# Blocksparse attention in one fused layer: edge scores of four heads in one reduction, and another placing of the maxima chunks

## The chip, the cores and the metric

One core of one Trainium2 chip runs the whole kernel. The metric is device time in microseconds, from three runs of which the median counts. A profile of a further execution gives the rows below. TensorE multiplies matrices into PSUM, VectorE (DVE) reduces, ScalarE (ACT) takes exponentials and copies, GpSimd (POOL) masks and adds in SBUF, and SyncE (SP) issues the transfers.

## The reference

The layer is attention and a routed feed-forward layer, each between a layer norm and a second layer norm with a residual. The attention part is where the change lies:

```python
qkv = jnp.einsum('bsh,oh->bso', hidden_states, w_qkv) + b_qkv
...
q = _rope(q, cos, sin)
k = _rope(k, cos, sin)
...
mask = _blocksparse_mask(S)
scores = jnp.einsum('bqhd,bkhd->bhqk', q, k) * SM_SCALE
scores = jnp.where(mask[None, None], scores, jnp.finfo(scores.dtype).min)
probs = jax.nn.softmax(scores, axis=-1)
ctx = jnp.einsum('bhqk,bkhd->bqhd', probs, v).reshape(B, S, HIDDEN)
out = jnp.einsum('bsh,oh->bso', ctx, w_dense) + b_dense
```

There are 2 sequences of 2048 positions, 32 query heads of 32 columns, and 8 key/value heads, each shared by four query heads. The mask works on blocks of 64: query block i sees key block j if j <= i and either i - j < 16 or j + 1 is a multiple of 8 (a "vertical" block), with causality inside the blocks.

## The kernel before

Three stages follow one another: `project` (the first layer norm, queries, keys, values), `attend`, and `finish` (the dense matmul, the second norm, the feed-forward layer). All edits are in `attend` and in the functions that plan it.

`attend` works through 64 units. A unit is 512 queries of one key/value head of one sequence, with its four query heads; four units make a round (one head of one sequence), and there are 16 rounds. Units 0 to 3 of a round hold query tiles 0 to 3, 4 to 7, 8 to 11 and 12 to 15, each of 128 rows.

**Two passes over the scores.** The first pass finds the row maxima. TensorE multiplies one query tile of one head by up to 512 keys into a PSUM bank (a *chunk*, function `chunk`, lines 1091 to 1112; three banks `ps_m` taken in turn, two of which are named ps_d in the profile), and VectorE reduces that bank to one column of `part_max` (lines 1065 and 1068). `max_segments` lists the pieces of a tile: in units 2 and 3 one edge piece of 64 keys, which for tiles over 11 also gets the vertical block and so is 128 wide (line 1108), and two of 512. The diagonal piece, and an edge piece that only the first 64 rows see, go through a masked reduction (line 1065), the rest through a plain one. When a unit's chunks are done, VectorE reduces `part_max` to `neg_max` (line 1074), TensorE turns it into a row (line 1118), ScalarE copies that (line 984), and SP sends it into the 97th row of the queries, so that the second pass gets scores from which the maximum is already taken away.

**Phases.** The second pass goes phase by phase: a unit has 4, 8, 9 or 10 phases, written by hand in `PLAN`, 31 in a round. A phase holds one key block of 128 keys, in a few cases with a second piece. TensorE computes the scores of its four heads (line 1131, three banks `ps_s`), ScalarE takes the exponentials (line 1019), GpSimd masks (lines 930, 935), and TensorE weighs the values (line 1149). Sums of the exponentials are taken by GpSimd, which adds the phases (lines 950, 959; roles "first of the sum" and "added by GpSimd"), or, in phases with the role "summed by TensorE", by further matmuls with ones (line 1158).

**The order on TensorE** is fixed in the program. In step k it issues: the row that was placed there; then, head by head, the scores of phase k + 1, with the chunks placed in step k spread behind them; then the weighing of phase k, and its ones matmuls. `place_maxima` (line 597) chooses the step of each chunk: it adds up `phase_time` of the phases, sets due times for each unit's chunks (three phases ahead of its scores), and spreads the chunks, counted one by one, evenly along the hull of those points.

**ScalarE** copies the finished output (`out_o`) and sum (`out_sum`) of the unit before, at the first and third phase of a unit and ahead of that step's exponentials. **GpSimd** works in order too: in each step it adds phase k, then masks phase k + 1.

Of the kernel before, what the change touches and what calls it, by code (L numbers as in the profile page):

```python
# [31 lines left out]
P = 128  # L32
# [30 lines left out]
def max_segments(tile):  # L63


    end = (tile + 1) * P
    if tile < LT:
        start, pieces = 0, []
        while end - start > 0:
            width = (end - start) % 512 or 512  # L70
            pieces.append((start, width))
            start += width
        return pieces
    start = (tile - LT) * P + BLOCK
    return [(start, BLOCK)] + [(start + BLOCK + i * 512, 512) for i in range(2)]

# [34 lines left out]

def bank_width(tile, seg):

    width = max_segments(tile)[seg][1]
    return width + BLOCK if seg == 0 and has_vertical(tile) else width

# [473 lines left out]

def phase_time(pieces):

    return sum(4 * max(0.118, 0.00045 * (end - start)) + 0.0019 * (end - start) + 0.1
               for _, start, _, end in pieces) + 0.35


def place_maxima(phases, chunks):

    units = BATCH * GROUPS * UPB
    times, first_at = [], []  # L600
    for w in range(units):
        first_at.append(len(times))
        times += [phase_time([piece for pieces, _ in phase for piece in pieces]) for phase in phases[w % UPB]]
    began = [0.0, *itertools.accumulate(times)]
    count = [len(chunks[w % UPB]) for w in range(units)]
    done = [0, *itertools.accumulate(count)]
# [11 lines left out]
    at = lambda c: next(a[0] + (b[0] - a[0]) * (c - a[1]) / (b[1] - a[1])  # L618
                        for a, b in zip(hull, hull[1:]) if c <= b[1])

    prelude, slots, k = [], [[] for _ in times], 0
    for w in range(units):
        for c in range(count[w]):
            if done[w] + c + 1 <= hull[0][1]:
                prelude.append(("chunk", w, c))
            else:
                time = at(done[w] + c + 1)
# [3 lines left out]
        if done[w + 1] <= hull[0][1]:  # L631
# [30 lines left out]
def attend(nc, masks, ident, q_hi, q_lo, k_hi, k_lo, v_in, o_out, sum_out, w_dense, w_all, wd, wa, context):  # L662

    assert BATCH * GROUPS // 2 == KC
    PHASES = [phases_of(u) for u in range(UPB)]
    CHUNKS = [[(tl, h, c) for h in range(QPG) for tl in range(TPG)
               for c in range(len(max_segments(u * TPG + tl)))] for u in range(UPB)]
    UNITS = BATCH * GROUPS * UPB
# [33 lines left out]
    with ExitStack() as ctx:  # L702
# [10 lines left out]
        total = [sb(f"total{i}", [P, QPG, TG]) for i in range(2)]  # L713
        part_max = sb("part_max", [P, QPG * TPG, 3])
        neg_max = [sb(f"neg_max{i}", [P, QPG * TPG]) for i in range(2)]
# [6 lines left out]
        idn = context.ident  # L722
        mask_diag, mask_edge = sb("mask_diag", [P, 512]), sb("mask_edge", [P, 2 * BLOCK])
        masked = [sb(f"masked{i}", [P, 512], BF16) for i in range(2)]
# [11 lines left out]
        chunk_done = sem("chunk_done")  # L736
        reduced = sem("reduced")
        neg_done = sem("neg_done")
        rowt_done = sem("rowt_done")
# [53 lines left out]
        def _(sp):  # L793
# [51 lines left out]
            load_q(0)  # L845
            sp.dma_start(mask_diag[:], masks[:, 0:512]).then_inc(consts_in, 16)
            sp.dma_start(mask_edge[:], masks[:, 512:512 + 2 * BLOCK]).then_inc(consts_in, 16)
            sp.dma_start(idn[:], ident).then_inc(consts_in, 16)
# [129 lines left out]
        def _(act):  # L978
# [49 lines left out]
            for k, w in enumerate(unit_of):  # L1028
                if w > 0 and k == phase0[w]:
                    out_o(w - 1)  # L1030
                if w > 0 and k == phase0[w] + 2:
                    out_sum(w - 1)
# [13 lines left out]
        def _(dve):  # L1046
            dve.wait_ge(consts_in, 48)

            def maxima(w, c):

                if c == 0 and w > 0:
                    dve.wait_ge(neg_done, w)
                tl, h, seg = CHUNKS[w % UPB][c]
                tile = (w % UPB) * TPG + tl
                width = bank_width(tile, seg)
                diag = seg == len(max_segments(tile)) - 1
                edge = tile >= LT and seg == 0 and not edge_is_vertical(tile)
                into = part_max[:, h * TPG + tl, seg:seg + 1]
                bank = ps_m[number["chunk", w, c] % 3][:, 0:width]
                dve.wait_ge(chunk_done, chunk0[w] + c + 1)  # L1060
                if diag or edge:
                    if c >= 2:
                        dve.wait_ge(reduced, chunk0[w] + c - 1)
                    mask = mask_diag[:, 512 - width:512] if diag else mask_edge[:, 2 * BLOCK - width:2 * BLOCK]
                    dve.tensor_tensor_reduce(masked[c % 2][:, 0:width], bank, mask, 1.0, NEG,  # L1065
                                             ALU.add, ALU.max, into).then_inc(reduced, 1)
                else:
                    dve.reduce_max(into, bank, AX.X).then_inc(reduced, 1)  # L1068
                if c == len(CHUNKS[w % UPB]) - 1:
                    n_seg = len(max_segments((w % UPB) * TPG))  # L1070
                    dve.wait_ge(reduced, chunk0[w] + c + 1)
                    if w >= 2:
                        dve.wait_ge(row_done, w - 1)
                    dve.tensor_reduce(neg_max[w % 2][:], part_max[:, :, 0:n_seg], AX.X, ALU.max,
                                      negate=True).then_inc(neg_done, 1)
# [11 lines left out]
        def _(pe):  # L1087
            def chunk(w, c):


                tl, h, seg = CHUNKS[w % UPB][c]
                tile = (w % UPB) * TPG + tl
                start, width = max_segments(tile)[seg]
# [8 lines left out]
                lhs = qp[w % 4][0:3 * HD, h, tl * P:(tl + 1) * P]  # L1102
                if seg == 0 and has_vertical(tile):

                    vert = (VERT - 1) * BLOCK
                    step = start - vert
                    rhs = k[0:3 * HD, vert:vert + 2 * step].rearrange("p (a b) -> p a b", a=2)[:, :, 0:BLOCK]
                    mm = pe.matmul(bank[:, 0:2 * BLOCK], lhs, rhs, start=True, stop=True)
                else:
                    mm = pe.matmul(bank[:, 0:width], lhs, k[0:3 * HD, start:start + width],  # L1110
                                   start=True, stop=True)
                mm.then_inc(chunk_done, 1)
# [73 lines left out]

            pe.wait_ge(consts_in, 48)
            maxima(prelude)
# [4 lines left out]
            for k, w in enumerate(unit_of):  # L1193
# [451 lines left out]
```

## Time and profile before

| | us |
|---|---|
| median of three runs (3269.01 to 3277.35) | 3269.31 |
| the profiled execution | 3268.0 |
| its span, first to last instruction | 3266.3 |
| attention, from the first chunk to the last weighing | 1756.7 |
| the second and the fifteenth round | 107.2 and 107.0 |

In rows of the timeline the first number is the start in us from the beginning of the span, the second the length; in brackets stands how long the engine was idle before, and what ended that. PEld is TensorE's weight loading, which overlaps its matmuls. A matmul's row includes its way through the array, so rows overlap and the starts tell the pace. In rows of a stretch the length is followed by busy time and, in brackets, number of instructions of TensorE, its weight loads, VectorE, ScalarE and GpSimd, and then by the granted clock as a share of full speed, the DMA engines' mean busy share and GB/s.

### The profile page before, as it was taken

The numbers are of one execution on the slowest core, as the hardware profiler recorded it, in microseconds if no ns is written. First come the engines' busy times: TensorE is split into PE (matmuls) and PEld (weight loads), VectorE is DVE, ScalarE is ACT, GpSimd is POOL, SyncE is SP. The second block draws the span as 40 slices with busy tenths as digits, with TensorE's granted clock in tenths as the row PEclk, the third lists the DMA queues.
The fourth block names the chain that finished last, engine by engine and source line by source line (L and its number), as shares of the span: only waits on it lengthen the run. The fifth ranks groups of instructions, "written<-read, shape, count | busy, mean of one in ns | idle before, by whom it ended". The sixth has DMA issues, their size and how long they took to land. (4 is left out here: it accounts for less than half of the span.)

```text
span 3266.3 us, 52620 instructions
## 1 busy us (share of the span) xinstructions
PE 3136.1 (96%) x18656; PEld 2174.2 (67%) x18656; DVE 2073.7 (63%) x5630; ACT 1352.6 (41%) x3047; POOL 1735.2 (53%) x1059
## 2 busy tenths in 40 slices
PE   7999999799999999999999999999879999999997
PEld 5888888555555555555555555555469999988886
DVE  7677765566666666666666666666435555555554
ACT  3222222156666566656666666666611111111121
POOL 2222222258887787878787878788812222222221
PEclk9999999799999999999999999999989999999998
DMA  5333332413212222222122221231152332222221
GB/s 177 117 125 126 117 110 84 124 30 81 64 34 71 73 57 59 60 68 67 51 57 67 74 64 37 68 80 38 55 186 85 88 84 78 78 78 78 78 78 39
DMA packets 214054, 260.03 MB, mean 80 GB/s; under 512 B 48160, under 2 KB 131616, under 8 KB 213792
## 3 DMA queue, kind: packets, MB, share of 16 engines
q1 hardware_dynamic: 213792, 256.68, 27.2%
q8 instruction: 148, 2.42, 0.3%
q14 instruction: 114, 0.93, 0.1%
HBM read 165.85 MB, written 90.24 MB: 78 GB/s over the span
## 5 line engine op out<-in xcount | busy, mean ns | idle before, releaser
L1019 ACT ACTIVATE probs<-ps_s 128x512 f32<-128x512 f32 (+3 forms) x2368 | 954.9, 500 | 472.3 <-PE ps_s L1131 466.1
L959 POOL TENSOR_TENSOR total<-total,probs 128x2048 f32<-128x2048 f32 (+6 forms) x288 | 809.4, 2811 | 33.1 <-POOL total L959 2.7
L1131 PE MATMUL ps_s<-qp,kp 97*128 97x512 f32 (+3 forms) x2368 | 778.6, 378 | 7.9 <-ACT probs L1019 3.9
L1131 PEld LDWEIGHTS ps_s<-qp,kp 97*128 97x128 f32 x2368 | 423.8, 191 | 383.9 <-ACT probs L1019 176.0
L1065 DVE CUSTOM_DVE_ANT_0 masked<-ps_d,mask_diag 128x512 bf16<-128x512 f32 (+2 forms) x678 | 427.3, 635 | 207.8 <-PE ps_d L1110 203.7
L1110 PE MATMUL ps_d<-kp,qp 96*128 96x512 f32 (+3 forms) x1360 | 514.9, 386 | 29.7 <-DMA ident_sb<-ident_dram 16.6
L1149 PE MATMUL ps_o<-probs,v_a 128*32 128x512 f32 (+6 forms) x4736 | 481.5, 494 | 21.8 <-POOL probs L935 13.1
L1068 DVE TENSOR_REDUCE part_max<-ps_d 128x1 f32<-128x512 f32 (+4 forms) x606 | 344.4, 572 | 112.2 <-PE ps_d L1110 103.5
L1345 POOL TENSOR_TENSOR rstd<-var_eps,minus_half_f 128x1 f32<-128x1 f32 x96 | 52.9, 551 | 549.9 <-DVE var_eps L1417 549.9
L1110 PEld LDWEIGHTS ps_d<-kp,qp 96*128 96x128 f32 x1360 | 260.9, 193 | 110.7 <-DVE part_max L1065 41.7
L329 POOL TENSOR_TENSOR swapped<-swapped,cos_sin 128x512 f32<-128x512 f32 x80 | 128.9, 1611 | 351.4 <-DVE swapped L418 351.4
L950 POOL TENSOR_TENSOR total<-probs 128x1536 f32<-128x1536 f32 (+1 forms) x64 | 275.4, 4303 | 67.7 <-ACT probs L1019 64.9
L930 POOL TENSOR_SCALAR_AFFINE_SELECT probs<-probs 128x512 f32<-128x512 f32 x256 | 163.2, 637 | 257.8 <-ACT probs L1019 257.8
L1065 DVE CUSTOM_DVE_ANT_0 masked<-ps_m,mask_diag 128x512 bf16<-128x512 f32 (+3 forms) x346 | 220.1, 636 | 94.2 <-PE ps_m L1110 93.9
L1110 PE MATMUL ps_m<-kp,qp 96*128 96x512 f32 (+4 forms) x688 | 260.8, 379 | 6.5 <-DVE part_max L1068 1.4
L479 PE MATMUL ps_qk<-xt_hi,wqk_hi 128*128 128x512 f32 x640 | 257.0, 402 | 2.1 <-DVE xt_lo L393 1.4
L479 PE MATMUL ps_qk<-xt_hi,wqk_lo 128*128 128x512 f32 x640 | 255.0, 398 | 0.0
L479 PE MATMUL ps_qk<-xt_lo,wqk_hi 128*128 128x512 f32 x640 | 253.2, 396 | 0.0
L369 ACT ACTIVATE raw<-ps_qk,bqk 128x512 f32<-128x512 f32 x80 | 55.0, 687 | 394.8 <-PE ps_qk L479 388.5
L586 PE MATMUL ps_d<-wd_hi,ctx_hi 128*128 128x512 f32 x512 | 207.1, 405 | 10.4 <-DVE a_sb L1429 6.3
L586 PE MATMUL ps_d<-wd_hi,ctx_lo 128*128 128x512 f32 x512 | 203.7, 398 | 0.0
L586 PE MATMUL ps_d<-wd_lo,ctx_hi 128*128 128x512 f32 x512 | 201.6, 394 | 0.0
(131 smaller groups left out, 5172.5 us busy)
## 6 DMA issues: line engine op xcount, KB each, us to landing
qp<-q_hi SPq DMA_DIRECT2D x128, 256.0 KB, 3.8
xin<-x_dram SPq DMA_DIRECT2D x32, 512.0 KB, 4.0
q_hi<-hi SPq DMA_DIRECT2D x64, 256.0 KB, 2.0
q_lo<-lo SPq DMA_DIRECT2D x64, 256.0 KB, 2.4
qp<-q_lo SPq DMA_DIRECT2D x64, 256.0 KB, 4.5
o_all<-o_sb SPq DMA_DIRECT2D x64, 256.0 KB, 2.2
ctx_t<-o_all SPq DMA_DIRECT2D x32, 512.0 KB, 6.2
inv<-inv_sums SPq DMA_DIRECT2D x128, 128.0 KB, 5.9
```

What stands on the lines that cost most here:

```text
L329: pool.tensor_tensor(swapped[r % 2][:], swapped[r % 2][:], cos_sin[j][:, 1, :], ALU.mult).then_inc(sin_done, 1)
L479: mm = pe.matmul(ps_qk[(j * QK_TILES + r) % 4][:], w[:, k, r * P:(r + 1) * P], x_t[j][:, k, :], start=(k == 0 and part == 0), stop=(k == K ...
L586: mm = pe.matmul(bank, parts[x_part][:, k, :], weights[w_part][:, k, cols], start=(j == 0), stop=(last and j == 3 * KC - 1))
L930: pool.affine_select(out=p, in_=p, compare_op=ALU.is_ge, fill=0.0, base=0, pattern=[[0, QPG], [1, P]], channel_multiplier=-1).then_inc(fix ...
L950: pool.tensor_tensor(into[:, :, start:TG], probs[gs % 4][:, :, start:TG], probs[(gs + 1) % 4][:, :, start:TG], ALU.add).then_inc(added, 1)
L959: pool.tensor_tensor(into[:, :, start:end], into[:, :, start:end], probs[gs % 4][:, :, start:end], ALU.add).then_inc(added, 1)
L1019: last = act.activation(probs[gs % 4][:, h, start:end], ps_s[tile % 3][:, start:end], ACT.Exp)
L1065: dve.tensor_tensor_reduce(masked[c % 2][:, 0:width], bank, mask, 1.0, NEG, ALU.add, ALU.max, into).then_inc(reduced, 1)
L1068: dve.reduce_max(into, bank, AX.X).then_inc(reduced, 1)
L1110: mm = pe.matmul(bank[:, 0:width], lhs, k[0:3 * HD, start:start + width], start=True, stop=True)
L1131: mm = pe.matmul(ps_s[tile % 3][:, start:end], kp[w // UPB % 2][0:3 * HD + 1, key * P:(key + 1) * P], qp[w % 4][0:3 * HD + 1, h, start:end ...
L1149: mm = pe.matmul(ps_o[h * HD:(h + 1) * HD, start:end], v_sb[w // UPB % 2][:, key, :], probs[gs % 4][:, h, start:end], start=(gs == slot0[w ...
```

## The change

1. The edge piece is no longer a segment of each head's tile. `max_segments` gives the two pieces of 512 alone; a new kind of chunk (h is None) computes the edge blocks of all four heads of a tile with four short matmuls into one bank, and VectorE reduces it at once to 4 x 1 columns (unit 2: one block, bank 256 wide) or 4 x 2 (unit 3: two blocks, bank 512 wide). The mask of the edge block is gone; instead a memset per unit puts the mask value into `part_max` for rows 64 to 127 of the tiles whose edge is not vertical, before the final reduction, with a semaphore of its own (`edges_off`). A round has 120 chunks instead of 144. Chunks now go tile by tile, with the heads inside.
2. `phase_time` counts the columns of a phase twice where TensorE also sums it; `place_maxima` spreads chunks by `chunk_time`, which grows with the width, no longer by number.
3. In a step without a row, where the burst before (weighing and ones matmuls) has at least 1024 columns, chunks are issued ahead of each score, no longer behind it.
4. `out_o` and `out_sum` are issued behind the second of the four exponentials of their step.
5. The mask in DRAM is 512 columns wide, and one transfer of constants is dropped.

```diff
+    start = max(end - LT * P, 0)
+    first = (end - start) % 512 or 512
+    return [(start, first)] + [(at, 512) for at in range(start + first, end, 512)]
...
+def edge_blocks(unit):
+    tile = unit * TPG
+    return 0 if tile < LT else 1 + has_vertical(tile)
...
-def phase_time(pieces):
-    return sum(4 * max(0.118, 0.00045 * (end - start)) + 0.0019 * (end - start) + 0.1
-               for _, start, _, end in pieces) + 0.35
+def phase_time(pieces, role):
+    columns = sum(end - start for _, start, _, end in pieces)
+    scores = sum(4 * max(0.118, 0.00045 * (end - start)) for _, start, _, end in pieces)
+    return scores + 0.0017 * columns * (2 if role == WEIGHED else 1) + 0.35
+
+def chunk_time(unit, tl, h, seg):
+    width = QPG * BLOCK * edge_blocks(unit) if h is None else max_segments(unit * TPG + tl)[seg][1]
+    return 0.3 + 0.00104 * width
...
-    CHUNKS = [[(tl, h, c) for h in range(QPG) for tl in range(TPG)
-               for c in range(len(max_segments(u * TPG + tl)))] for u in range(UPB)]
+    CHUNKS = [[chunk for tl in range(TPG)
+               for chunk in (*((tl, h, c) for h in range(QPG) for c in range(len(max_segments(u * TPG + tl)))),
+                             *([(tl, None, 0)] if edge_blocks(u) else []))] for u in range(UPB)]
...
                     for h in range(QPG):
                         exponents(gs, h)
+                        if h == 1 and w > 0 and k == phase0[w]:
+                            out_o(w - 1)
+                        if h == 1 and w > 0 and k == phase0[w] + 2:
+                            out_sum(w - 1)
...
+                if h is None:
+                    dve.reduce_max(of_head[:, :, tl, n_seg:n_seg + n_edge],
+                                   bank[:, 0:QPG * n_edge * BLOCK].rearrange("p (h s k) -> p h s k", h=QPG, k=BLOCK),
+                                   AX.X).then_inc(reduced, 1)
...
+                    if n_edge:
+                        tiles = sum(not edge_is_vertical(u * TPG + t) for t in range(TPG))
+                        dve.memset(of_head[P // 2:P, :, 0:tiles, n_seg + n_edge - 1], NEG).then_inc(edges_off, 1)
+                        dve.wait_ge(edges_off, w // UPB * 2 + u - 1)
...
+                for h in range(QPG):
+                    if has_vertical(tile):
+                        step = edge - vert
+                        rhs = k[0:3 * HD, vert:vert + 2 * step].rearrange("p (a b) -> p a b", a=2)[:, :, 0:BLOCK]
+                        mm = pe.matmul(bank[:, h * 2 * BLOCK:(h + 1) * 2 * BLOCK], query(h), rhs, start=True, stop=True)
+                    else:
+                        mm = pe.matmul(bank[:, h * BLOCK:(h + 1) * BLOCK], query(h), k[0:3 * HD, edge:start],
+                                       start=True, stop=True)
...
+            def burst(k):
+                return sum((end - start) * (2 if slots[gs][3] == WEIGHED else 1)
+                           for gs in slots_in[k] for _, start, _, end in slots[gs][2])
...
+                ahead = not rows and (k == 0 or burst(k - 1) >= 2 * TG)
                 for n, (gs, h) in enumerate(tiles):
+                    if ahead:
+                        upto = n * len(some) // len(tiles) + 1
+                        maxima(some[done:upto])
                     scores(gs, h)
-                    upto = (n + 1) * len(some) // len(tiles)
-                    maxima(some[done:upto])
+                    if not ahead:
+                        upto = (n + 1) * len(some) // len(tiles)
+                        maxima(some[done:upto])
```

## Rows read from the trace of the kernel before

**Rows 1.** Busy time by engine, the attention stretch: length, then engines, clock, DMA.

```profile
618.70:2375.40 1756.70, 1705.96 (x11392) 924.22 (x11392) 1167.95 (x3779) 1049.52 (x2591) 1377.92 (x800) 0.98 0.23 60
```

**Rows 2.** The same for the first and the fifteenth round.

```profile
641.11:772.14 131.03, 127.55 (x744) 69.22 (x743) 90.67 (x296) 67.04 (x162) 84.71 (x49) 0.89 0.17 42
...
2164.37:2271.37 107.00, 104.71 (x714) 57.05 (x713) 72.43 (x237) 65.42 (x163) 85.89 (x50) 1.00 0.22 56
```

**Rows 3.** Timeline, unit 3 of the fifteenth round, scores and chunks of one phase.

```profile
2254.49 0.40 PE L1110 MATMUL ps_d<-kp,qp 96*128 96x512 f32 x1
...
2254.73 0.40 PE L1131 MATMUL ps_s<-qp,kp 97*128 97x512 f32 x1
...
2255.54 0.69 DVE L1068 TENSOR_REDUCE part_max<-ps_m 128x1 f32<-128x512 f32 x1
...
2255.91 0.19 PE L1110 MATMUL ps_d<-kp,qp 96*128 96x64 f32 x1
...
2256.29 0.49 PE L1110 MATMUL ps_m<-kp,qp 96*128 96x512 f32 x1 [0.19 <-DVE part_max L1068]
```

**Rows 4.** Line 1110 in the attention stretch: idle us and times, until.

```profile
  DVE part_max L1065: 63.2, 184
  DVE part_max L1068: 46.0, 168
```

**Rows 5.** The same line in the fifteenth round.

```profile
  DVE part_max L1065: 3.4, 10
  DVE part_max L1068: 2.6, 9
```

**Rows 6.** Timeline, unit 3: GpSimd's masks, and the weighing of phase 7.

```profile
2252.82 0.64 POOL L930 TENSOR_SCALAR_AFFINE_SELECT probs<-probs 128x512 f32<-128x512 f32 x1 [2.85 <-ACT probs L1019]
...
2258.20 1.91 POOL L935 TENSOR_SCALAR_AFFINE_SELECT probs<-probs 128x2048 f32<-128x2048 f32 x1
...
2260.17 1.07 PE L1149 MATMUL ps_o<-probs,v_a 128*32 128x512 f32 x8 [0.50 <-POOL probs L935]
```

**Rows 7.** Timeline: weighings in unit 0, and in unit 2 behind a mask.

```profile
2173.45 0.43 PE L1149 MATMUL ps_o<-probs,v_a 128*32 128x128 f32 x8 [0.53 <-POOL probs L930]
...
2225.97 0.41 POOL L935 TENSOR_SCALAR_AFFINE_SELECT probs<-probs 128x256 f32<-128x256 f32 x1
...
2226.53 0.80 PE L1149 MATMUL ps_o<-probs,v_a 128*32 128x256 f32 x11
```

**Rows 8.** VectorE's groups in the fifteenth round: busy us, mean ns.

```profile
L1068 DVE TENSOR_REDUCE part_max<-ps_d 128x1 f32<-128x512 f32 x23 | 15.8, 689 | 7.0 <-PE ps_d L1110 6.9
...
L1065 DVE DVE_READ_ACCUMULATOR2_ANT part_max<- 128x1 f32 x88 | 7.3, 83 | 0.0
...
L1065 DVE CUSTOM_DVE_ANT_0 masked<-ps_m,mask_edge 128x128 bf16<-128x128 f32 x11 | 3.2, 288 | 3.2 <-PE ps_m L1108 3.1
...
L1065 DVE CUSTOM_DVE_ANT_0 masked<-ps_d,mask_edge 128x64 bf16<-128x64 f32 x7 | 1.5, 221 | 1.6 <-PE ps_d L1110 1.6
...
L1068 DVE TENSOR_REDUCE part_max<-ps_d 128x1 f32<-128x256 f32 x3 | 1.3, 419 | 0.0
```

**Rows 9.** Timeline: short matmuls of TensorE, and what follows them.

```profile
2178.10 0.19 PE L1110 MATMUL ps_d<-kp,qp 96*128 96x64 f32 x1
...
2178.44 0.39 PE L1110 MATMUL ps_m<-kp,qp 96*128 96x512 f32 x1
...
2195.39 0.27 PE L1108 MATMUL ps_m<-kp,qp 96*128 96x128 f32 x1
...
2195.61 0.45 PE L1110 MATMUL ps_d<-kp,qp 96*128 96x512 f32 x1
```

**Rows 10.** Waits in the fifteenth round: us in total, times, longest.

```profile
PEld ps_m L1118 <- DVE neg_max L1074: 0.8, 1, 0.8
```

**Rows 11.** Timeline, unit 3 of the last round, without chunks.

```profile
2342.39 0.49 PE L1131 MATMUL ps_s<-qp,kp 97*128 97x512 f32 x1 [0.28 <-ACT probs L1019]
...
2365.34 1.69 PE L1149 MATMUL ps_o<-probs,v_a 128*32 128x512 f32 x8 [3.65 <-POOL probs L935]
```

More of the change, by code:

```diff
@@ L66, in max_segments @@
     end = (tile + 1) * P
[L67 to L75, printed above, removed]
+    start = max(end - LT * P, 0)
+    first = (end - start) % 512 or 512
+    return [(start, first)] + [(at, 512) for at in range(start + first, end, 512)]
 def has_vertical(tile):
@@ L602, in place_maxima @@
         first_at.append(len(times))
-        times += [phase_time([piece for pieces, _ in phase for piece in pieces]) for phase in phases[w % UPB]]
+        times += [phase_time(*slot) for slot, in phases[w % UPB]]
     began = [0.0, *itertools.accumulate(times)]
-    count = [len(chunks[w % UPB]) for w in range(units)]
-    done = [0, *itertools.accumulate(count)]
+    done = [0, *itertools.accumulate(sum(chunk_time(w % UPB, *c) for c in chunks[w % UPB]) for w in range(units))]
     due = [(0.0, done[1]), (began[2] - 0.01, done[2])]
@@ L618, in place_maxima @@
     at = lambda c: next(a[0] + (b[0] - a[0]) * (c - a[1]) / (b[1] - a[1])
-                        for a, b in zip(hull, hull[1:]) if c <= b[1])
+                        for a, b in zip(hull, hull[1:]) if c <= b[1] + 1e-6)
     prelude, slots, k = [], [[] for _ in times], 0
     for w in range(units):
-        for c in range(count[w]):
-            if done[w] + c + 1 <= hull[0][1]:
+        total = done[w]
+        for c, chunk in enumerate(chunks[w % UPB]):
+            total += chunk_time(w % UPB, *chunk)
+            if total <= hull[0][1] + 1e-6:
                 prelude.append(("chunk", w, c))
             else:
-                time = at(done[w] + c + 1)
+                time = at(total)
                 while k + 1 < len(times) and began[k + 1] <= time:
@@ L630, in place_maxima @@
                 slots[k].append(("chunk", w, c))
-        if done[w + 1] <= hull[0][1]:
+        if total <= hull[0][1] + 1e-6:
             prelude.append(("row", w, 0))
@@ L713, in attend @@
         total = [sb(f"total{i}", [P, QPG, TG]) for i in range(2)]
-        part_max = sb("part_max", [P, QPG * TPG, 3])
+        part_max = sb("part_max", [P, QPG * TPG, 4])
         neg_max = [sb(f"neg_max{i}", [P, QPG * TPG]) for i in range(2)]
@@ L722, in attend @@
         idn = context.ident
-        mask_diag, mask_edge = sb("mask_diag", [P, 512]), sb("mask_edge", [P, 2 * BLOCK])
+        mask_diag = sb("mask_diag", [P, 512])
         masked = [sb(f"masked{i}", [P, 512], BF16) for i in range(2)]
@@ L737, in attend @@
         reduced = sem("reduced")
+        edges_off = sem("edges_off")
         neg_done = sem("neg_done")
@@ L845, in _ @@
             load_q(0)
-            sp.dma_start(mask_diag[:], masks[:, 0:512]).then_inc(consts_in, 16)
-            sp.dma_start(mask_edge[:], masks[:, 512:512 + 2 * BLOCK]).then_inc(consts_in, 16)
+            sp.dma_start(mask_diag[:], masks).then_inc(consts_in, 16)
             sp.dma_start(idn[:], ident).then_inc(consts_in, 16)
@@ L1028, in _ @@
             for k, w in enumerate(unit_of):
[L1029 to L1032, printed above, removed]
                 for what, unit, _ in items_in[k]:
@@ L1046, in _ @@
         def _(dve):
-            dve.wait_ge(consts_in, 48)
+            dve.wait_ge(consts_in, 32)
             def maxima(w, c):
@@ L1052, in maxima @@
                     dve.wait_ge(neg_done, w)
[L1053 to L1059, printed above, removed]
-                dve.wait_ge(chunk_done, chunk0[w] + c + 1)
@@ L1061, in maxima @@
-                if diag or edge:
+                u = w % UPB
+                tl, h, seg = CHUNKS[u][c]
+                segments = max_segments(u * TPG + tl)
+                n_seg, n_edge = len(segments), edge_blocks(u)
+                bank = ps_m[number["chunk", w, c] % 3]
+                of_head = part_max[:].rearrange("p (h t) s -> p h t s", t=TPG)
+                dve.wait_ge(chunk_done, chunk0[w] + c + 1)
+                if h is None:
+                    dve.reduce_max(of_head[:, :, tl, n_seg:n_seg + n_edge],
+                                   bank[:, 0:QPG * n_edge * BLOCK].rearrange("p (h s k) -> p h s k", h=QPG, k=BLOCK),
+                                   AX.X).then_inc(reduced, 1)
+                elif seg == n_seg - 1:
+                    width = segments[seg][1]
@@ L1062, in maxima @@
                     if c >= 2:
                         dve.wait_ge(reduced, chunk0[w] + c - 1)
-                    mask = mask_diag[:, 512 - width:512] if diag else mask_edge[:, 2 * BLOCK - width:2 * BLOCK]
-                    dve.tensor_tensor_reduce(masked[c % 2][:, 0:width], bank, mask, 1.0, NEG,
-                                             ALU.add, ALU.max, into).then_inc(reduced, 1)
-                else:
-                    dve.reduce_max(into, bank, AX.X).then_inc(reduced, 1)
-                if c == len(CHUNKS[w % UPB]) - 1:
-                    n_seg = len(max_segments((w % UPB) * TPG))
+                    dve.tensor_tensor_reduce(masked[c // n_seg % 2][:, 0:width], bank[:, 0:width],
+                                             mask_diag[:, 512 - width:512], 1.0, NEG, ALU.add, ALU.max,
+                                             part_max[:, h * TPG + tl, seg:seg + 1]).then_inc(reduced, 1)
+                else:
+                    dve.reduce_max(part_max[:, h * TPG + tl, seg:seg + 1], bank[:, 0:segments[seg][1]],
+                                   AX.X).then_inc(reduced, 1)
@@ L1071, in maxima @@
+                if c == len(CHUNKS[u]) - 1:
                     dve.wait_ge(reduced, chunk0[w] + c + 1)
+                    if n_edge:
+                        tiles = sum(not edge_is_vertical(u * TPG + t) for t in range(TPG))
+                        assert all(edge_is_vertical(u * TPG + t) for t in range(tiles, TPG))
+                        dve.memset(of_head[P // 2:P, :, 0:tiles, n_seg + n_edge - 1], NEG).then_inc(edges_off, 1)
+                        dve.wait_ge(edges_off, w // UPB * 2 + u - 1)
@@ L1092, in chunk @@
                 tile = (w % UPB) * TPG + tl
-                start, width = max_segments(tile)[seg]
                 gi = w // UPB
@@ L1101, in chunk @@
                 free_ring(pe, number["chunk", w, c])
[L1102 to L1111, printed above, removed]
+                query = lambda h: qp[w % 4][0:3 * HD, h, tl * P:(tl + 1) * P]
+                if h is not None:
+                    start, width = max_segments(tile)[seg]
+                    pe.matmul(bank[:, 0:width], query(h), k[0:3 * HD, start:start + width], start=True, stop=True
+                              ).then_inc(chunk_done, 1)
+                    return
+                start = max_segments(tile)[0][0]
+                vert, edge = (VERT - 1) * BLOCK, start - BLOCK
+                for h in range(QPG):
[6 more added lines that the diff above has]
+                                       start=True, stop=True)
                 mm.then_inc(chunk_done, 1)
@@ L1618 @@
     lora_a = arr(L0_ffn_A).reshape(ER, HID)
-    masks = np.zeros((P, 512 + 2 * BLOCK), np.float32)
-    masks[:, 512 - P:512][np.triu_indices(P, 1)] = NEG
-    masks[P // 2:, 512 + BLOCK:] = NEG
+    masks = np.zeros((P, 512), np.float32)
+    masks[:, 512 - P:][np.triu_indices(P, 1)] = NEG
     given = {
```

7 lines of the change are left out of this document (2 added, 5 removed).

## The prediction

> **What bounds the kernel now.** I read the page, then stretches. Attention, from the first maxima chunk to the last weighing, takes 1756.7 us of the span, and all that the change edits lies there. TensorE is busy 1706 us of it, GpSimd 1378, VectorE 1168, ScalarE 1050 [rows 1]. Matmul rows overlap, so the 97% says where the work is, not that TensorE is full. The stage has 16 rounds of four units, one for each key/value head of each batch. The first takes 131.0 us, with a granted clock of 0.89; the fifteenth 107.0, at 1.00 [rows 2]. Rounds 2 to 14 are like the fifteenth, so a gain in a steady round counts some fifteen times.
>
> How far is TensorE from full in one? A 512-wide score starts 0.24 us after the 512-wide chunk before it (2254.49 and 2254.73 [rows 3]), though each row is 0.40 long, so I looked for waits between starts. The place is the same phase [rows 3]: a chunk behind each of four scores, then a fifth behind the fourth. The fourth is 64 wide and starts at 2255.91, the fifth at 2256.29, and its row names VectorE as what it waited for. It needs the second chunk's bank (three banks in turn), whose reduction ran from 2255.54 for 0.69 us, to 2256.23. Four gaps and three banks: the chunk that waits is the fifth. In the whole stage this line waited 63.2 and 46.0 us for VectorE, 109 us in 352 waits, 0.31 each [rows 4]. In the steady round it is 3.4 + 2.6 = 6.0 us in 19 waits [rows 5]. Fifteen of those are 90; the first round holds most of the other 19.
>
> **The change part by part. Placement.** Before, a phase of 512 columns is planned at 0.92 + 0.97 + 0.1 + 0.35 = 2.34 us, weighed by ones matmuls or not, and chunks are spread by number, 144 in a round of 31 phases. That puts five chunks into 24 of the 31, three or four into the rest. After, such a phase counts 2.14 us, or 3.01 when it is weighed with ones, and a chunk 0.83 us at 512 wide, 0.57 at 256. A round holds 120 chunks, 92.4 us by the formula, over 69.1 us of planned phases, 1.34 per us: a plain phase gets 2.14 x 1.34 / 0.83 = 3.4 wide chunks, a phase with ones 4.8, and nine in a round are of that kind. Carried through the phases, this leaves five chunks or more in ten of 31 (two have six narrow ones).
>
> So 14 phases of a round lose their fifth chunk. In the ten that keep it the fourth is mostly 512 wide and takes 0.24 us itself, where the 64-wide one streams an eighth of that. In the case shown [rows 3] the fifth would come at 2256.15, not 2255.94, and wait some 0.15, not 0.35. What is left is 10 x 0.15 = 1.5 of 6.0 us, 4.5 saved in a round. Bounds: 0, if wider chunks wait as long as five mixed ones did; 6.0.
>
> **Where it is given back.** GpSimd masks and adds in order, and in places TensorE already waits for it. In unit 3 the exponentials of phase 6 release GpSimd at 2252.82; masks, additions and at 2258.20 a mask of 1.91 us follow, to 2260.11, and the weighing that needs it starts at 2260.17, with 0.50 us of idle put down to it [rows 6]. If TensorE comes earlier there, it waits longer. The same holds in unit 0 (0.53 us before 2173.45) and in unit 2, where the weighing at 2226.53 follows the mask's end at 2226.38 [rows 7]. One phase with a fifth chunk stands before each of the three: 3 x 0.31, about 1.0 us, is lost. Net 3.5 in a round, 52 us in fifteen.
>
> **Edge pieces.** VectorE before, in a round: 12 masked reductions of 64 columns (three tiles of four heads) at 0.221, with an accumulator read of 0.083 each, and 4 plain ones taken at the same; 12 masked of 128 at 0.288 + 0.083 and 4 plain taken at 0.288 [rows 8]: 4.5 + 5.6 = 10.1 us. After: 4 over 256 columns at 0.419 and 4 over 512 at 0.689, 4.4 us, and two memsets. No memset of that shape is in the trace: below nothing, above the 0.288 of a 128-wide reduction; I take 0.2. VectorE loses 5.3 us of the 72.4 in a round [rows 2]. It isn't the bound over a round, so this counts mainly in the first, where two units' chunks crowd into early phases. Of the 19 us of waits outside steady rounds I take 5 (bounds 0 and 19).
>
> TensorE makes the same 32 short matmuls in a round. Before, the start after a 64-wide one's successor comes late: the edge chunk at 2178.10 and the score behind it take 0.34 us until the chunk at 2178.44, against 0.24 for a score alone, so the edge costs 0.10 [rows 9]. After, four stand in a row. Short neighbours start some 0.11 us apart: 0.22 for the two from 2195.39 to 2195.61 [rows 9]. That is about 0.42 for four either way: nothing. Bounds: 0.1 us a quartet either way, 13 us over 128. The Trainium skill ("TensorE: Matmul & The Clock Gate", Back-to-back issue gap) gives a stream of load and matmul pairs of 128 columns about 81 ns each; the rows show 110, and by the page a quartet takes 0.32 (an estimate) and the sum comes out 13 us lower.
>
> **Row of maxima.** Unit 3's last chunk becomes a 512-wide edge chunk, and behind it on VectorE stand a wait, the memset, a wait and the final reduction; the row's transpose and all of TensorE behind it wait for that. Before, one of four transposes in the round waits 0.8 us [rows 10]. I add 0.3 us a round, 4 us in fifteen (bounds 0 and 0.69, one such reduction). SP issues the row's transfer two phases or more before scores need it, as before, and its other issues keep their places. Unit 1's row moves one phase later, still four ahead of its scores.
>
> **At nothing.** Chunks go ahead of scores in four phases of a round: the same instructions, VectorE 0.24 us earlier, the first exponential as much later, with a phase's time to spare before its weighing. ScalarE's copies of o and sum move behind two exponentials: no instruction more, and TensorE's wait for o comes after four scores; at most 0.2 us a round, 3 in all. One transfer less at the start, one issue of SP: under 1 us.
>
> **Sum.** The profiled execution took 3268.0 us, 1.7 of them around the span; the median of the runs is 3269.3. 3268 - 52 - 5 + 4 = 3215.
>
> **Rivals.** *GpSimd becomes the bound.* It is busy 85.9 of 107.0 us in a round [rows 2], and in the last round, with no chunks left, TensorE waits 3.65 us for it in unit 3 [rows 11]: what the missing chunks gave is gone. If two thirds of the 4.5 us are lost at such places, 1.5 a round is left: 3268 - 22 + 4 = 3250. Against: before phase 6 of unit 3 GpSimd idles 2.85 us [rows 6]. *All waits for VectorE go*, the first round's too: 3268 - 90 - 8 = 3170. Against: ten phases keep a fifth chunk. *It does nothing*: with fewer chunks between scores, the fourth score waits for the first exponential, 0.28 us with none between [rows 11]. Against: three wide chunks put it 0.7 us later. 3268. *Slower*: the reduction over four heads and two blocks pays its fixed part for each of eight pieces. 128 columns take 0.288 and 512 take 0.689, so 0.154 is fixed; seven more of that are 1.1 us for each of unit 3's four chunks, three more 0.46 for each of unit 2's: 6.2 us of VectorE a round. If all of it reaches TensorE, through the third bank and the transpose: 3268 + (6.2 - 3.5) x 15 = 3309; it is slower from 4.2 us on. *Short neighbours at 0.08 us*, if weight loads overlap further: 3268 - 53 - 13 = 3202; the page named above says so.
>
> **How the numbers follow.** The forecast, 3190 to 3240, gets 0.54, short neighbours inside it 0.04; GpSimd 0.14; all waits gone 0.12; nothing 0.09; slower 0.07. A change is told from none at 0.3%, 10 us. Faster: 0.54 + 0.04 + 0.14 + 0.12 = 0.84; same 0.09; slower 0.07. The range takes in the two cases beside the forecast: 3168 to 3257.
>
> **What would show it.** Right: chunks wait for VectorE some 170 times instead of 352, 35 to 50 us in all; a steady round takes 103 to 104.5 us, with VectorE busy 67; edge reductions take 0.42 and 0.69 us; weighings wait longer for GpSimd in units 0 and 3. Wrong: an eight-piece reduction over 1 us, transposes waiting over 1 us, short neighbours over 0.15 us apart, or a wait for GpSimd in most phases.

## The result, and the profile after

The changed kernel took 3248.45 us (median of 4 runs, 3246.96 to 3248.91) against 3269.19 for the kernel before on the same chip: a ratio of 0.993, interval 0.9913 to 0.9947. It is 21 us faster; 53 were forecast. The direction and the range held, the size did not.

Busy time by engine after, first the attention stretch, then the first round, then the fifteenth; columns as in [rows 1].

```profile
619.90:2353.50 1733.60, 1677.32 (x11376) 910.64 (x11379) 1127.81 (x3043) 1051.53 (x2590) 1378.15 (x800) 0.98 0.24 61
642.30:768.86 126.56, 124.24 (x736) 68.13 (x736) 86.64 (x234) 66.63 (x162) 84.99 (x49) 0.88 0.17 41
2144.09:2249.82 105.73, 103.02 (x713) 56.12 (x714) 70.03 (x191) 65.57 (x164) 85.89 (x50) 1.00 0.23 57
```

The steady round fell from 107.00 us [rows 2] to 105.73; 103 to 104.5 were forecast. The first round fell by 4.5 us. VectorE's busy time fell by 2.4 us in the round, where 5.3 were forecast.

The wide chunks' line (1117 now) after: idle us and times until, over the whole run (left out: two waits for a transfer ahead of attention).

```profile
  DVE part_max L1072: 37.8, 100
...
  DVE part_max L1076: 20.0, 39
  DVE part_max L1065: 12.6, 15
```

Waits for VectorE on this line fell from 109 us in 352 [rows 4] to 70.4 in 154. But line 1110 before held the 64-wide edge pieces too, and the line of the 128-wide ones (1108) shows no wait at all. After, the edge chunks have two lines of their own, 1126 (four 128-wide matmuls) and 1128 (four 64-wide), and these wait as well:

```profile
  DVE part_max L1072: 20.0, 32
```

```profile
  DVE part_max L1072: 3.1, 16
```

All chunks together waited 93.5 us in 202 waits, 16 us less than before; 35 to 50 us in some 170 were forecast. In the fifteenth round they fell only from 6.0 [rows 5] to 5.3 (1.9 + 1.1 + 0.8 on line 1117, 1.3 + 0.2 on the edges' lines). Other lines grew. The weighing's line in the fifteenth round, first before (line 1149), then after (line 1167):

```profile
  issue: 4.8, 21
  POOL probs L930: 1.8, 3
  POOL probs L935: 1.2, 2
  ACT probs L1019: 1.1, 5
```

```profile
  issue: 7.0, 20
  POOL probs L934: 4.0, 6
  ACT probs L1023: 2.4, 8
  POOL probs L939: 0.9, 2
  ACT o_sb L996: 0.8, 2
```

Weighings wait 4.9 us for GpSimd instead of 3.0, 2.4 instead of 1.1 for the exponentials, and for something that did not stand there before at all: ScalarE's copy of o. The timeline after, where unit 0 of the fifteenth round begins, shows it:

```profile
2142.44 0.87 ACT L1023 ACTIVATE probs<-ps_s 128x384 f32<-128x384 f32 x2 [1.98 <-PE ps_s L1149]
...
2143.20 0.60 ACT L996 ACTIVATE o_sb<-ps_o 128x512 f32<-128x512 f32 x1
...
2143.67 0.89 ACT L1023 ACTIVATE probs<-ps_s 128x384 f32<-128x384 f32 x2
...
2144.09 1.07 PE L1167 MATMUL ps_o<-probs,v_a 128*32 128x512 f32 x8 [0.42 <-ACT o_sb L996]
2144.73 0.64 POOL L934 TENSOR_SCALAR_AFFINE_SELECT probs<-probs 128x512 f32<-128x512 f32 x1 [3.48 <-ACT probs L1023]
```

ScalarE idles 1.98 us, computes two exponentials, and only then copies o out of its bank, which the first weighing of the new unit needs. TensorE stands 0.42 us for it; the last two exponentials come behind the copy, GpSimd's masks behind those.

### The profile page after: what moved, and what is told of

It reads as the page before. It is cut to its first block and busy times, and to the rows that moved or that the text cites. A ratio compares the mean times of both kernels' runs of the same rounds, so it can differ in the third digit from the quotient of the medians.

```text
span 3247.0 us, 51499 instructions
## 1 busy us (share of the span) xinstructions
PE 3108.7 (96%) x18656; PEld 2160.6 (67%) x18656; DVE 2033.4 (63%) x4894; ACT 1355.2 (42%) x3047; POOL 1735.5 (53%) x1059
## 5 line engine op out<-in xcount | busy, mean ns | idle before, releaser
L1023 ACT ACTIVATE probs<-ps_s 128x512 f32<-128x512 f32 (+3 forms) x2368 | 971.6, 497 | 550.2 <-PE ps_s L1149 504.7
L1072 DVE CUSTOM_DVE_ANT_0 masked<-ps_d,mask_diag 128x512 bf16<-128x512 f32 (+3 forms) x686 | 432.2, 636 | 245.0 <-PE ps_d L1117 228.7
L1117 PE MATMUL ps_d<-kp,qp 96*128 96x512 f32 (+3 forms) x1196 | 468.3, 399 | 18.5 <-DMA ident_sb<-ident_dram 16.8
L1076 DVE TENSOR_REDUCE part_max<-ps_d 128x1 f32<-128x512 f32 (+1 forms) x510 | 316.7, 621 | 111.4 <-PE ps_d L1117 107.9
L1117 PEld LDWEIGHTS ps_d<-kp,qp 96*128 96x128 f32 x1196 | 229.9, 193 | 88.9 <-DVE part_max L1072 25.1
L1167 PEld LDWEIGHTS ps_o<-probs,v_a 128*32 128x32 f32 x4736 | 104.2, 109 | 202.9 <-issue 100.5
L1117 PE MATMUL ps_m<-kp,qp 96*128 96x512 f32 (+3 forms) x596 | 237.8, 399 | 0.5
L581 PE MATMUL ps_d<-wd_hi,ctx_hi 128*128 128x512 f32 x512 | 207.1, 404 | 10.7 <-DVE a_sb L1457 6.6
```

What stands on the lines that cost most here:

```text
L581: mm = pe.matmul(bank, parts[x_part][:, k, :], weights[w_part][:, k, cols], start=(j == 0), stop=(last and j == 3 * KC - 1))
L1023: last = act.activation(probs[gs % 4][:, h, start:end], ps_s[tile % 3][:, start:end], ACT.Exp)
L1072: dve.tensor_tensor_reduce(masked[c // n_seg % 2][:, 0:width], bank[:, 0:width], mask_diag[:, 512 - width:512], 1.0, NEG, ALU.add, ALU.max ...
L1076: dve.reduce_max(part_max[:, h * TPG + tl, seg:seg + 1], bank[:, 0:segments[seg][1]], AX.X).then_inc(reduced, 1)
L1117: pe.matmul(bank[:, 0:width], query(h), k[0:3 * HD, start:start + width], start=True, stop=True).then_inc(chunk_done, 1)
L1167: mm = pe.matmul(ps_o[h * HD:(h + 1) * HD, start:end], v_sb[w // UPB % 2][:, key, :], probs[gs % 4][:, h, start:end], start=(gs == slot0[w ...
```

## The experiments

All were timed beside the kernel before, on several chips, where its medians lay between 3269.6 and 3271.9 us; a ratio is against the kernel before on the same chip. Unit and round lengths below are differences of the starts of the first weighings, as means over rounds 2 to 15.

### Copies at their old place

```diff
             for k, w in enumerate(unit_of):
+                if w > 0 and k == phase0[w]:
+                    out_o(w - 1)
+                if w > 0 and k == phase0[w] + 2:
+                    out_sum(w - 1)
...
-                        if h == 1 and w > 0 and k == phase0[w]:
-                            out_o(w - 1)
-                        if h == 1 and w > 0 and k == phase0[w] + 2:
-                            out_sum(w - 1)
```

> The changed kernel with the copies of o and of the sum at their old place, ahead of the exponentials. Theory M (the copies between the exponentials cost time: the first weighing of a unit waits for o, 0.39 us in unit 0 of the fourteenth round, and the last two exponentials, which release GpSimd's chain, come 0.60 us later): a steady round falls from 105.7 to 104.4 to 104.7 us, the kernel from 3248 to 3229 to 3234; unit 0 of a round falls from 11.9 to 11.4 us. Theory G (GpSimd's queue takes what is saved, wherever the copies stand): within 4 us of 3248. Theory Q (four short matmuls in a row cost more on TensorE than four apart): within 4 us of 3248.

3232.32 us, ratio 0.9889 (0.9875 to 0.9902): 16 us below the changed kernel. The opposite edit moves the two copies in the kernel before and changes nothing else.

> The kernel before with nothing changed but the copies, behind the second exponential. Theory M: slower, 3277 to 3287 us from 3269, with unit 0 of a round 0.4 to 0.6 us longer and waits of the first weighing of a unit for the copy of o. Theories G and Q: no change, within 4 us of 3269.

3280.11 us, ratio 1.0031 (1.002 to 1.0042): 10.5 us slower than before, with unit 0 of a round 0.48 us longer (11.91 against 11.43). The move costs time with or without the rest. A third kernel tells the two copies apart: of the first edit it makes only the part of `out_o`.

> The changed kernel with only the copy of o back ahead of the exponentials of its step; the copy of the row sums stays between the second and the third. With both copies back it took 3232.3 us, as changed 3248.4. Theory A, the first weighing of each unit waits for the copy of o, and the last two exponentials of that step come 0.6 us later: all of the 16 us belong to o, 3230 to 3235. Rival B, each copy costs its length between the exponentials wherever it stands: half each, about 3240. Rival C, the copy of the sums costs it all: 3246 to 3250.

3232.9 us, ratio 0.988 (0.9865 to 0.9896). All of the 16 us belong to the copy of o; the copy of the sums between the exponentials costs nothing that can be told. The same place in this kernel:

```profile
2127.87 0.60 ACT L996 ACTIVATE o_sb<-ps_o 128x512 f32<-128x512 f32 x1 [1.58 <-PE ps_sum L1176]
2128.37 1.64 ACT L1023 ACTIVATE probs<-ps_s 128x384 f32<-128x384 f32 x4
2129.51 1.07 PE L1167 MATMUL ps_o<-probs,v_a 128*32 128x512 f32 x8
2130.17 0.64 POOL L934 TENSOR_SCALAR_AFFINE_SELECT probs<-probs 128x512 f32<-128x512 f32 x1 [3.08 <-ACT probs L1023]
```

Here ScalarE idles 1.58 us and then copies while the scores are still being computed. The weighing's row shows no wait, and GpSimd idles 3.08 us ahead of its mask, not 3.48. It is the same in all four units of a round (means of rounds 2 to 15). In the changed kernel the first weighing of a unit starts 0.10 to 0.26 us after the end of the copy, here 1.04 to 1.41. Counted from the first score of the step, the copy ahead makes the first exponential at most 0.13 us later, but the last one ends 0.31 to 0.49 us earlier. Each of the four units shortens (11.91, 25.42, 32.09, 36.36 to 11.67, 25.23, 31.93, 35.98 us): 0.97 us a round, 15.5 in sixteen.

### The merged edges alone

The edges are merged as in the changed kernel; chunks are spread by number over the old phase times, the copies stand at their old place, and no chunk goes ahead of a score.

```diff
 def phase_time(pieces, role):
-    columns = sum(end - start for _, start, _, end in pieces)
-    scores = sum(4 * max(0.118, 0.00045 * (end - start)) for _, start, _, end in pieces)
-    return scores + 0.0017 * columns * (2 if role == WEIGHED else 1) + 0.35
+    return sum(4 * max(0.118, 0.00045 * (end - start)) + 0.0019 * (end - start) + 0.1
+               for _, start, _, end in pieces) + 0.35
...
 def chunk_time(unit, tl, h, seg):
-    width = QPG * BLOCK * edge_blocks(unit) if h is None else max_segments(unit * TPG + tl)[seg][1]
-    return 0.3 + 0.00104 * width
+    return 1
...
-                ahead = not rows and (k == 0 or burst(k - 1) >= 2 * TG)
+                ahead = False
```

> The edge pieces of four heads in one chunk, 120 chunks spread by number over the old phase times (mostly four in a phase, five in four of 31), copies and the order of chunks and scores as before. Theory M: most of the gain that the forecast had put into fewer chunks is there, 3225 to 3240 us. Theory G: 3244 to 3256, because the waits for GpSimd grow as in the changed kernel. Theory Q: 3250 to 3262, with gaps of over 0.15 us between the short matmuls.

3212.94 us, ratio 0.9829 (0.9816 to 0.9843): 57 us faster than before, 12 below the lowest that a theory had, and the best of all kernels here. The merge as run takes in the chunks' new order, tile by tile, and the dropped mask of the edges; these were not run apart. The wide chunks' line over its whole run, idle until (below a wait for a transfer):

```profile
  DVE part_max L1074: 13.8, 56
  DVE part_max L1070: 11.3, 37
```

Waits for VectorE are 25.1 us, and 7.7 on the edge chunks' two lines: 32.8 against 109 [rows 4]. Counted in the plans, the phases with five chunks or more fall from 24 of 31 to 4, because 120 chunks instead of 144 are spread over the same phases; the changed kernel's plan has 10. The steady round takes 103.7 us, inside the forecast's 103 to 104.5.

### The new planned times

The opposite: the kernel before, whose edges stay 24 separate chunks, with the new `phase_time` and a `chunk_time` by width.

> The kernel before with the new planned times of phases and chunks alone: 144 chunks, four in plain phases and six or seven in phases with ones matmuls. If the number of chunks in a phase sets the waits (three banks, four gaps), as all theories but Q take it, five phases fewer have a fifth chunk but ten have a sixth or seventh: 3255 to 3272 us. If the balance against the length of the phase sets them, 3235 to 3250.

3302.04 us, ratio 1.0104 (1.009 to 1.0118): 32 us slower, beyond both ranges. The plan puts six or seven chunks into each of the nine phases of a round weighed with ones, and chunks wait 129 us for VectorE instead of 109. With the merged edges the same question is asked by the changed kernel with the copies back and `ahead = False`:

> The changed kernel with the copies at their old place and chunks always behind the scores: the merged edges and the new planned times are left. Theory P (the 19 us between this kernel's parents, 3232 with the new placing and 3213 with placing by number, come from the planned times, which take chunks out of unit 0, where TensorE waits for GpSimd anyway, and put five and six into other phases): 3228 to 3236. Theory A (they come from the chunks ahead of the scores, which make the first exponential later): 3212 to 3220.

3231.72 us, ratio 0.9875 (0.9862 to 0.9889): 19 us more than with the old times (15 by the ratios). Its two lines in the fifteenth round, idle until, first the chunks', then the weighing's:

```profile
  DVE part_max L1072: 1.1, 4
  DVE part_max L1076: 0.3, 1
```

```profile
  issue: 6.0, 21
  POOL probs L934: 3.5, 6
  ACT probs L1023: 2.1, 7
  POOL probs L939: 0.9, 2
...
```

The chunks' waits are 1.4 us, and 0.6 on the edges' lines; in the merged edges alone they are 1.3 and 0.4. So they don't explain why the round takes 104.67 us, not 103.66. The weighings wait 4.4 us for GpSimd. With the merged edges alone it is 3.5, by the rows most of the difference:

```profile
  POOL probs L937: 2.1, 3
...
  POOL probs L932: 1.4, 4
```

Unit 0 holds 10 chunks instead of 12 and doesn't get shorter for it (11.68 against 11.55 us), while unit 3, with 44 instead of 42, takes 0.93 more. Two kernels split the two planned times, each starting from the merged edges alone: one with the new `phase_time`, one with the new `chunk_time`.

> The merged edges with the new time of a phase, but chunks spread by number, copies at their old place and no chunks ahead. The plan has 9 of 31 phases with five chunks or more (one of six in units 2 and 3 each, two in unit 2), 11 chunks in unit 0, 43 in unit 3. With old times the merge took 3212.9 us (4 such phases, 12 and 42 chunks), with both new times 3231.7 (10 such phases, 10 and 44). Theory A, crowded phases ahead of ones weighings cost the 19 us: 5 of the 6 additional ones are here, 3225 to 3231. Rival B, moving chunks from unit 0 to unit 3 costs it: half of the move is here, about 3222. Rival C, weighing chunks by width costs it: 3213.

> The merged edges with the old time of a phase, but chunks spread by their new times (0.83 us at 512 wide, 0.57 at 256), copies at their old place and no chunks ahead. The plan has 5 of 31 phases with five chunks or more (one of six, one of seven narrow ones), 12 chunks in unit 0, 43 in unit 3. Theory A, crowded phases cost the 19 us between 3212.9 and 3231.7: one of six more, 3213 to 3217. Rival B, chunks moved from unit 0 to unit 3: unit 0 keeps its 12, so 3213 to 3217 too. Rival C, weighing chunks by width costs it, by setting the crowded phase where chunks are narrow and the row of maxima late: 3227 to 3232.

3253.16 us (0.9944, 0.9931 to 0.9956) and 3228.76 us (0.9869, 0.9856 to 0.9883). Either alone costs, 40 and 16 us, and the costs don't add: both together cost 19. The first is beyond what any theory expected. The second lies where the theory that weighing by width costs it had put it, but the number of crowded phases, five against four, says nothing of it. With the new phase times alone, two phases of unit 2 and one of unit 3 hold six chunks. The one of unit 3:

```profile
2238.93 0.41 PE L1116 MATMUL ps_d<-kp,qp 96*128 96x512 f32 x1
2239.18 0.40 PE L1116 MATMUL ps_m<-kp,qp 96*128 96x512 f32 x1
...
2240.28 0.50 PE L1116 MATMUL ps_d<-kp,qp 96*128 96x512 f32 x1
...
2240.88 0.19 PEld L1116 LDWEIGHTS ps_m<-kp,qp 96*128 96x128 f32 x1 [0.42 <-DVE part_max L1071]
2240.89 0.49 PE L1116 MATMUL ps_m<-kp,qp 96*128 96x512 f32 x1
```

The last starts 0.61 us behind the one ahead of it, with no score between, and the row of its weight load names VectorE as what it waited for; without a wait two such starts lie 0.25 apart (2238.93 and 2239.18). In the whole run chunks wait 65.9 us for VectorE here, 33 more than in the merged edges alone: by the rows, most of the 40. The new chunk times alone leave the chunk waits where they were (32.9 us) and pay elsewhere: weighings wait 94.0 us for GpSimd, not 68.1, and 51.3 for the exponentials, not 28.3. Phase 7 of unit 3 shows it:

```profile
2218.16 1.91 POOL L938 TENSOR_SCALAR_AFFINE_SELECT probs<-probs 128x2048 f32<-128x2048 f32 x1
...
2220.13 1.06 PE L1166 MATMUL ps_o<-probs,v_a 128*32 128x512 f32 x8 [1.04 <-POOL probs L938]
```

### Chunks ahead of scores

The merged edges alone, with the rule for `ahead` back in.

> Merged edges placed by number, copies at the old place, and chunks ahead of the scores behind a long burst. Theory P: within 5 us of 3213. Theory A: 3225 to 3235, with longer waits of the scores for ScalarE or of the weighings for the exponentials in those phases.

3217.37 us, ratio 0.9832 (0.9819 to 0.9846). The ratio is that of the merged edges alone; with the new times it is 3232.32 against 3231.72. Chunks ahead change nothing that the runs' times can tell; in the profiles a steady round is 0.18 and 0.15 us longer with them, some 2 us in all. But they change the rows. The chunks' line, idle until, over the whole run:

```profile
  DVE part_max L1070: 28.9, 69
  DVE part_max L1063: 13.4, 16
  DVE part_max L1074: 9.3, 39
```

Its waits for VectorE are 51.6 us instead of 25.1, and with the edge chunks' lines 71.6 instead of 32.8, at nearly the same time in total. A likely reading, not tested by itself: a chunk that stands first shows on its own row a wait that the score ahead of it would cover. So the 93.5 us after the change aren't comparable with the 109 before it.

### Is GpSimd the bound?

From the kernel with the copies back, GpSimd's additions in phases 2 and 3 of unit 0 cover only 32 columns per head.

```diff
+                        if w % UPB == 0:
+                            end = start + 32
```

> As the kernel with the copies back, but in unit 0 of each round GpSimd adds only 32 of the columns of phases 2 and 3 (the sums of those queries are left incomplete). Theory G, now for unit 0 alone (GpSimd's queue holds it, so that chunks taken from it save nothing there): unit 0 falls from 11.7 to 10.3 to 10.7 us and the kernel from 3232 to 3209 to 3218. If GpSimd doesn't hold it: within 4 us of 3232.

3223.2 us, ratio 0.9849 (0.9835 to 0.9862): 9 us less, between the two theories' ranges. Unit 0 shortens from 11.68 to 11.10 us, where 10.3 to 10.7 were expected. Its rows show why not more:

```profile
2122.65 3.48 POOL L954 TENSOR_TENSOR total<-probs 128x1536 f32<-128x1536 f32 x1 [0.18 <-POOL probs L934]
...
2127.33 0.64 PE L1169 MATMUL ps_o<-probs,v_a 128*32 128x256 f32 x8 [0.44 <-POOL probs L934]
...
2129.84 0.43 PE L1169 MATMUL ps_o<-probs,v_a 128*32 128x128 f32 x8
```

The weighing of phase 3 no longer waits; that of phase 2 still does, for a mask that follows the full addition of phases 0 and 1 (3.48 us, up to 2126.13). So GpSimd holds unit 0, by 0.58 us at least. If it holds it, chunks there should be free, so the merged edges were planned with at least 2.34 us for each phase of unit 0: 16 chunks there, and no phase of the round has more than four.

```diff
-        times += [phase_time(*slot) for slot, in phases[w % UPB]]
+        times += [max(phase_time(*slot), 0.0 if w % UPB else 2.34) for slot, in phases[w % UPB]]
```

> Merged edges placed by number, with the phases of unit 0 planned at no less than 2.34 us, so that unit 0 gets 16 chunks instead of 12 and no phase of a steady round has more than four. Theory P with G: chunks in unit 0 hide behind the waits for GpSimd, so unit 0 grows by less than the 0.94 us of the four chunks, the rest of the round shrinks by it and by the waits of the four five-chunk phases: 3198 to 3208 from 3213. If unit 0 isn't held: 3212 to 3218.

3218.41 us, ratio 0.9833 (0.9819 to 0.9846): no gain over the merged edges alone, where 3198 to 3208 had been expected. Four more chunks left unit 0 at 11.56 us, so they are free there. Units 1 and 2 gained 0.65 us a round. Unit 3 lost 1.1 with two chunks fewer:

```profile
2187.05 0.28 PE L1134 MATMUL ps_d<-ident_sb,neg_max 128*16 128x128 f32 x1 [0.28 <-DVE neg_max L1085]
...
2210.72 1.06 PE L1165 MATMUL ps_o<-probs,v_a 128*32 128x512 f32 x8 [1.23 <-POOL probs L937]
...
2216.16 0.28 PE L1134 MATMUL ps_d<-ident_sb,neg_max 128*16 128x128 f32 x1 [0.45 <-DVE neg_max L1085]
```

Row transposes now wait for the maxima (3.7 us in the four of the fifteenth round, against 1.7 in two with the merged edges alone, by their weight loads), and the weighing of phase 7 waits 1.23 us for GpSimd.

## Why the prediction was wrong, step by step

The change consists of four parts with different signs. From the kernel before: merged edges -57 (3212.9), new planned times +19 (3231.7), chunks ahead 0 (3232.3), the copy of o +16 (3248.4). These medians come from different chips; each set against the kernel before on its own chip, the parts are -57, +16, +3 and +17 us, and in a steady round of the profiles -3.43, +1.02, +0.15 and +0.97. Two steps of the prediction failed: what is given back was put too low, and the copy of o was put at next to nothing.

**Fifth chunks wait for a bank: right.** The forecast left 1.5 of 6.0 us in a steady round; with all but the copies and the chunks ahead it is 2.0, and in the whole run 41.6 us in 142 waits, inside the 35 to 50 forecast. But the forecast counted the fewer chunks and the new planned times as one, under "Placement", and counted crowded phases only under the new plan. The merge alone, at old times, brings the gain and more; the new times take a part of it back. (The planned phases of a round add up to 69.3 us, not 69.1; nothing hangs on that.)

**"Where it is given back": the mis-sized term.** The forecast gave 1.0 us a round to GpSimd. With the new plan and the copies at their old place, the round fell by 2.4 us (107.1 to 104.67), not by the net 3.5: 15 x 1.1, some 16 us, are missing. The weighings' rows name where: waits for GpSimd grew from 3.0 to 4.4 us, 1.4 instead of the 1.0 forecast, and those for the exponentials, of which the sum had nothing, from 1.1 to 2.1. Why this plan makes them grow stays open. That chunks left unit 0, where they are free, is a part of it at most: 10, 12 or 16 of them there leave its length as it is, but unit 3 is longer both with two chunks more (0.93 us) and with two fewer (1.1). Either new time alone costs as well, with 11 and 12 chunks in unit 0, and each plan brings its own waits, some on six-chunk phases, some on GpSimd. A rule that ranks the plans was not found.

**"At nothing": wrong for the copy of o.** "TensorE's wait for o comes after four scores; at most 0.2 us a round, 3 in all." It cost 16. The text looked at TensorE's position and not at ScalarE's. Ahead of the exponentials the copy fits into time in which ScalarE would idle. Between them it waits for two exponentials, so that it ends just before the weighing that needs its bank, and it pushes back the last two by 0.3 to 0.5 us a unit, for which GpSimd and the weighing wait. How the 16 us divide between these two waits is not shown. For the copy of the sums and, within some 2 us, for the chunks ahead the step was right.

**Edge pieces.** On TensorE right. The timeline after, four 64-wide matmuls in a row and the next start:

```profile
2148.49 0.58 PE L1128 MATMUL ps_d<-kp,qp 96*128 96x64 f32 x4
...
2148.91 0.42 PE L1149 MATMUL ps_s<-qp,kp 97*128 97x128 f32 x2
```

0.42 us for four, as reckoned, so the short-neighbours rival (0.32) falls here; starts of neighbours lie 0.11 us apart for 128 columns too. On VectorE the first round's term held in size: it fell by 4.5 us where 5 were forecast. But that it was VectorE's lighter work is not shown, since the merge alone brings 8.2 (131.03 to 122.83) and the rest of the change takes some back. VectorE's busy time was sized wrongly: of the 5.3 us, 2.0 were 24 accumulator reads, which overlap the next instruction, as the reductions' own rows do in part (below).

**Row of maxima: too high.** A transpose waits for the maxima once in the round, 0.8 us, as before [rows 10]; the 4 us did not come.

**The rivals.** *Slower*, by eight pieces each paying a fixed part, is refuted by the reduction's row (below). *GpSimd becomes the bound* named 3250, close to the result, by a mechanism that holds a part of it: its waits grew, and lightening it in unit 0 gives 9 us. But 16 of the 33 missing us are a copy on ScalarE, which no rival named, so that it came so close is in part luck. The measured time lies inside the stated range for the same reason: the range took in this rival.

## What to carry to other kernels

When one edit lowers the number of work items and another re-plans where they stand, count the crowded stretches for each edit alone: here they were counted for both at once, and the merge's gain hid what the plan costs. A copy that frees a bank belongs where its engine idles, and moving it is costed on its own engine's row, with what stands behind it in that queue, not only at the reader's wait. Work taken out of a stretch that another engine holds saves nothing there; what it costs where it goes has to be measured.

## What the runs showed of the hardware

VectorE's groups after, in the fifteenth round: busy us, mean ns.

```profile
L1065 DVE TENSOR_REDUCE part_max<-ps_d 128x8 f32<-128x512 f32 x4 | 2.8, 688 | 1.2 <-PE ps_d L1126 1.2
L1065 DVE TENSOR_REDUCE part_max<-ps_d 128x4 f32<-128x256 f32 x4 | 1.7, 423 | 1.3 <-PE ps_d L1128 1.3
...
L1083 DVE MEMSET part_max<- 64x12 f32 x2 | 0.1, 68 | 0.1
```

A reduction of 512 columns into eight results takes what one into a single result takes: 688 ns here, 689 in [rows 8]. The memset takes 68 ns, a third of what the sum allowed for it. The accumulator's read of 83 ns costs no time of its own where work is waiting: at 2144.01 the read and the next reduction start together, and so do 692 of the kernel's 1024 reads with what follows them. The row of a reduction overlaps the next one too: the one at 2143.40 is 0.68 us long, and the next starts after 0.61.

```profile
2143.40 0.68 DVE L1072 CUSTOM_DVE_ANT_0 masked<-ps_d,mask_diag 128x512 bf16<-128x512 f32 x1
...
2144.01 0.08 DVE L1072 DVE_READ_ACCUMULATOR2_ANT part_max<- 128x1 f32 x1
2144.01 0.69 DVE L1076 TENSOR_REDUCE part_max<-ps_m 128x1 f32<-128x512 f32 x1
```
